# A dense output stage rebuilt from a ScalarE scale, a factor matmul and a VectorE sum, with part of it placed in an earlier gather stage

## The diff under test

In `g` the identity matmul goes; ScalarE multiplies the loaded rows by the rates, the factors are multiplied by the rates once for all nodes, and VectorE adds the factor matmul to the scaled rows. The first 30 quads are done in groups 18 to 48 of `c`, the other 68 in `g`. The making of the node rates goes from `e` to groups 9 to 16 of `c`; the two remaining layers of edge rates go from groups 20 and 30 to 5 and 7, and the bias rows from 10 to 3. The lookup matmuls in `c` use six banks instead of eight. Preparation semaphores are also merged (not shown).

```diff
+QC = 30
+Q0 = 18
...
         def c_tensor(pe):
...
+                    need(pe, "look_pick", t - 5)
+                    o = bank[t % 6][:, 0:HI]
...
+            def factors(q):
+                need(pe, "o_cT", q)
+                if q == 0:
+                    pe.wait_ge(S("n_scaled"), 1)
+                nc.tensor.transpose(bank[6][0:GT * CN, 0:P], node_factors(q), ident[:]).then_inc(S("o_tr"), 1)
+
+            def rows(q):
+                need(pe, "o_cT", q + 1)
+                need(pe, "o_row", q)
+                nc.tensor.matmul(bank[7][:], ccT[q % 4], DB[0:GT * CN, :, :].rearrange("p t f -> p (t f)"),
+                                 start=True, stop=True).then_inc(S("o_mm"), 1)
+            for g in range(NG):
+                look(g)
+                q = g - Q0
+                if 0 <= q < QC:
+                    factors(q)
+                if 0 <= q - 1 < QC:
+                    rows(q - 1)
...
+        def node_rows(a, q, frm, to):
+            for k in range(GT):
+                ins = nc.scalar.activation(to[:, k, :], frm[:, k * F:(k + 1) * F], ACT.Copy,
+                                           scale=alpha4[:, q * GT + k:q * GT + k + 1])
+            ins.then_inc(S("o_x"), 1)
+
+        def node_sum(v, q, to, b):
+            need(v, "o_mm", q + 1)
+            need(v, "o_x", q + 1)
+            v.tensor_tensor(to, b[:].rearrange("p (t f) -> p t f", f=F), to, ALU.add).then_inc(S("o_row"), 1)
...
         def c_vector(v):
...
-            extra = {10: rows_of_biases, 20: edge[1], 30: edge[2]}
+            node = rates_vector(v, 4, "n", cross, stat, alpha4, None, ntemps)
+
+            def scaled():
+                ch.link(v.tensor_tensor(cross[:, :, :], cross[:, :, :],
+                                        alpha4.unsqueeze(2).to_broadcast([P, NC, CN]), ALU.mult))
+                v.sem_inc(S("n_scaled"), 1)
+            extra = {3: rows_of_biases, 5: edge[1], 7: edge[2], 9: node[0], 11: node[1], 13: node[2], 15: node[3],
+                     16: scaled}
...
                 hid(g)
                 if g in extra:
                     extra[g]()
+                q = g - Q0 - 1
+                if 0 <= q < QC:
+                    node_sum(v, q, oq[q % 3], bank[7])
...
         def c_scalar(a):
...
             for g in range(NG + 1):
+                if g in extra:
+                    extra[g]()
                 if g < NG:
                     apply(g)
+                if 0 <= g - Q0 < QC:
+                    node(g - Q0)
                 if g:
                     copy(g - 1)
...
         def e_vector(v):
...
-                         (1, norm_var(v, "e"))], [lambda: x3_indices(v)] + rates_vector(v, 4, "n", cross, stat, alpha4, None, ntemp))
+                         (1, norm_var(v, "e"))], [lambda: x3_indices(v)])
...
         def g_tensor(pe):
...
-                nc.tensor.matmul(o, ident[:], dqf[:, q % DQ, :], start=True, stop=False)
-                nc.tensor.matmul(o, ecT[q % 4], DB[0:GT * CN, :, :].rearrange("p t f -> p (t f)"),
-                                 start=False, stop=True).then_inc(S("o_mm"), 1)
-            factors(0)
-            for q in range(NQD):
+                nc.tensor.matmul(bank[2 + q % 4][:], ecT[q % 4], DB[0:GT * CN, :, :].rearrange("p t f -> p (t f)"),
+                                 start=True, stop=True).then_inc(S("o_mm"), 1)
+            factors(QC)
+            for q in range(QC, NQD):
...
         def g_scalar(a):
-            for q in range(NQD):
+            for q in range(QC, NQD):
+                k = q - QC
                 need(a, "o_tr", q + 1)
                 need(a, "o_mm", q - 3)
                 nc.scalar.activation(ecT[q % 4], bank[q % 2][0:GT * CN, 0:P], ACT.Copy).then_inc(S("o_cT"), 1)
...
+                node_rows(a, q, dqf[:, k % DQ, :], oq[k % 4])
```

More of the change, by code:

```diff
@@ L196, in program @@
         est = sb("est", [P, NT, 2])
-        alpha4 = est[:, :, :].rearrange("p t n -> p (t n)")
         ecov = sb("ecov", [P, NT, CN])
@@ L217, in program @@
                 for t in (zf, Gf, blocks[4], blocks[5])]
+        alpha4 = xTf[:, 3 * GE:3 * GE + NC]
         hist = xTf[:, 4 * HI:5 * HI]
@@ L223, in program @@
         picked = msg[:, :, :, :].rearrange("p s t f -> p (s t f)").bitcast(BF16)[:, 0:GT * HI].rearrange("p (c n) -> p c n", n=HI)
-        etemp = cv[:, 0:4, 0:NT]
-        ntemp = [xTf[:, n * NC:(n + 1) * NC] for n in range(4)]
+        cvf = cv[:, :, :].rearrange("p n c -> p (n c)")
+        etemps = [cvf[:, n * NT:(n + 1) * NT] for n in range(4)]
+        ntemps = [cvf[:, 4 * NT + n * NC:4 * NT + (n + 1) * NC] for n in range(4)]
         ecT = [zf[0:GT * CN, n * P:(n + 1) * P] for n in range(4)]
+        oq = [t.rearrange("p (t f) -> p t f", f=F) for t in
+              [xTf[:, n * GE:(n + 1) * GE] for n in range(3)] + [Gf[:, 0:GE]]]
+        cdq = [dqf[:, 4, :], dqf[:, 5, :], Gf[:, 0:GE]]
+        ccT = [Gf[0:GT * CN, GE + n * P:GE + (n + 1) * P] for n in range(4)]
         hcT = [dqf[0:GT * CN, 4, n * P:(n + 1) * P] for n in range(4)]
@@ L368, in program @@
         REST = E - FULL * CH
+        PREP_PE = {name: n + 1 for n, name in enumerate(['endrows', 'degc', 'wt', 'bt', 'm3', 'wa', 'bb', 'hrow0'])}
+        PREP_DVE = {name: n + 1 for n, name in enumerate(['ends', 'links', 'tomake', 'biasc', 'attb', 'bcols'])}
         def prep_sync(sp):
@@ L442, in prep_tensor @@
             pe.wait_ge(S("shapes"), 8)
-            pe.wait_ge(S("ends"), 1)
+            pe.wait_ge(S("prep_dve"), PREP_DVE["ends"])
             nc.tensor.transpose(bank[5][0:NQ, 0:NQ], cv[0:NQ, 1, 0:1].to_broadcast([NQ, NQ]), ident[0:NQ, 0:NQ])
             nc.tensor.transpose(bank[5][0:NQ, P:P + NQ], cv[0:NQ, 1, CH - 1:CH].to_broadcast([NQ, NQ]),
-                                ident[0:NQ, 0:NQ]).then_inc(S("endrows"), 1)
-            pe.wait_ge(S("links"), 1)
+                                ident[0:NQ, 0:NQ]).then_inc(S("prep_pe"), 1)
+            pe.wait_ge(S("prep_dve"), PREP_DVE["links"])
             nc.tensor.matmul(bank[6][0:NQ, 0:1], linkf[0:NQ, :], cv[0:NQ, 6, CH - 1:CH], start=True, stop=True)
             nc.tensor.matmul(bank[6][0:NQ, 1:2], linkb[0:NQ, :], cv[0:NQ, 7, 0:1],
-                             start=True, stop=True).then_inc(S("degc"), 1)
-            pe.wait_ge(S("tomake"), 1)
+                             start=True, stop=True).then_inc(S("prep_pe"), 1)
+            pe.wait_ge(S("prep_dve"), PREP_DVE["tomake"])
             for m in range(5):
@@ L464, in prep_tensor @@
             nc.tensor.transpose(bank[0][:, 0:P], raw, ident[:])
-            nc.tensor.transpose(bank[0][:, P:2 * P], W3_s[:], ident[:]).then_inc(S("wt"), 1)
-            pe.wait_ge(S("biasc"), 1)
+            nc.tensor.transpose(bank[0][:, P:2 * P], W3_s[:], ident[:]).then_inc(S("prep_pe"), 1)
+            pe.wait_ge(S("prep_dve"), PREP_DVE["biasc"])
             for n in range(4):
                 ins = nc.tensor.transpose(bank[1][:, n * P:(n + 1) * P], biasc[:, n, :], ident[:])
-            ins.then_inc(S("bt"), 1)
-            nc.tensor.transpose(bank[7][:, 0:P], bias[:, 2, :], ident[:]).then_inc(S("m3"), 1)
-            pe.wait_ge(S("attb"), 1)
+            ins.then_inc(S("prep_pe"), 1)
+            nc.tensor.transpose(bank[7][:, 0:P], bias[:, 2, :], ident[:]).then_inc(S("prep_pe"), 1)
+            pe.wait_ge(S("prep_dve"), PREP_DVE["attb"])
             for n in range(2):
                 ins = nc.tensor.matmul(bank[2][:, n * P:(n + 1) * P], attb[:, n, :], W3T[:], start=True, stop=True)
-            ins.then_inc(S("wa"), 1)
-            pe.wait_ge(S("bcols"), 1)
+            ins.then_inc(S("prep_pe"), 1)
+            pe.wait_ge(S("prep_dve"), PREP_DVE["bcols"])
             for n in range(4):
                 ins = nc.tensor.matmul(bank[3][:, 4 * n:4 * n + 4], raw4[n], bT[:], start=True, stop=True)
-            ins.then_inc(S("bb"), 1)
+            ins.then_inc(S("prep_pe"), 1)
             pe.wait_ge(S("hcol"), 1)
-            nc.tensor.matmul(bank[4][:, 0:HW], hcol, W2x[:, 0:HW], start=True, stop=True).then_inc(S("hrow0"), 1)
+            nc.tensor.matmul(bank[4][:, 0:HW], hcol, W2x[:, 0:HW], start=True, stop=True).then_inc(S("prep_pe"), 1)
         rowsrc = [cv[:, 0, :], cv[:, 2, :], cv[:, 4, :], last, cv[:, 5, :]]
@@ L504, in prep_vector @@
             q = slice(0, NQ)
-            v.sem_inc(S("ends"), 1)
+            v.sem_inc(S("prep_dve"), 1)
             c.do(v.tensor_tensor(first[:], cv[:, 1, :], cv[:, 8, :], ALU.not_equal))
@@ L520, in prep_vector @@
                 c.do(v.tensor_scalar(to[:], frm[:], -1.0, BIG, ALU.add, ALU.mult))
-            v.wait_ge(S("endrows"), 1)
+            v.wait_ge(S("prep_pe"), PREP_PE["endrows"])
             c.do(v.scalar_tensor_tensor(linkf[q, :], bank[5][q, 0:NQ], cv[q, 1, CH - 1:CH], before[q, :],
@@ L534, in prep_vector @@
             c.hold()
-            v.sem_inc(S("links"), 1)
-            v.wait_ge(S("degc"), 1)
+            v.sem_inc(S("prep_dve"), 1)
+            v.wait_ge(S("prep_pe"), PREP_PE["degc"])
```

(151 more changed lines are left out.)

## The program it belongs to

```python
x = _layernorm(x + _L0_gnn_ref(x, src, dst, ...))
x = _layernorm(x + _L1_gnn_ref(x, edge_index, L1_gnn_W, L1_gnn_b))
x = _layernorm(x + _L2_gnn_ref(x, edge_index, edge_attr_64, ...))
x = _layernorm(x + _L3_gnn_ref(x, edge_index, L3_gnn_W, L3_gnn_att, L3_gnn_bias))
```

## The kernel as it stood

| | before |
|---|---|
| median of 3 runs | 3037.37 us |
| profiled execution, its own time | 3035.38 us |
| its span in the profile | 3033.6 us |
| busy: PE, DVE, POOL, ACT | 70%, 57%, 45%, 32% |
| mean granted TensorE clock | 0.644 |
| DMA, mean over the span | 136 GB/s |

### Its profile

One profiled execution on the slowest core, in us unless ns is written; L12 is line 12 of the kernel. 1 busy time (PEld: TensorE's weight loads), 2 busy tenths in 40 slices (PEclk: granted clock), 3 DMA queues, 4 the chain that ended last, 5 costly groups with the idle time before them and its releaser, 6 DMA issues.

```text
span 3033.6 us, 31015 instructions
## 1 busy us (share of the span) xinstructions
PE 2128.2 (70%) x7594; PEld 1274.7 (42%) x7594; DVE 1742.0 (57%) x6541; ACT 976.0 (32%) x2616; POOL 1371.0 (45%) x1388
## 2 busy tenths in 40 slices
PE   2676666776685434377477777999969999955664
PEld 1566666665573111166243333444422222233342
DVE  4433333334776656599477775888844344465563
ACT  0121112122573333255244444666630000022232
POOL 4555545651002666300455532666655444335655
PEclk9556556566555556555577778999975555555655
DMA  3334334444434545244366554333327777623331
GB/s 119 110 113 115 109 111 115 117 114 157 156 117 128 135 122 135 66 149 149 123 197 197 179 175 119 110 114 107 106 90 239 231 228 230 207 95 106 103 109 51
DMA packets 263542, 413.31 MB, mean 136 GB/s; under 512 B 81895, under 2 KB 98432, under 8 KB 263236
## 3 DMA queue, kind: packets, MB, share of 16 engines
q1 hardware_dynamic: 212404, 322.54, 34.0%
q0 software_dynamic: 43904, 75.95, 9.4%
q10 hardware_dynamic: 7056, 12.85, 1.1%
HBM read 232.59 MB, written 186.31 MB: 138 GB/s over the span
## 4 chain that ended last, share of the span: by engine, by line
DVE 18%; PE 17%; issue 9%; ACT 7%; another core or an unknown queue 5%; POOL 1%; DMA 1%; SPq 0%; POOLq 0%; DVEq 0%; ACTq 0%
PE bank L1832 6%; PE bank L1831 6%; DVE stats L657 4%; ACT outr L703 3%; DVE G L1127 2%; DVE big L1757 2%; DVE z L1409 2%; ACT big L1696 2%; DVE mv L666 2%; DVE z L1543 1%; PE bank L1822 1%; DVE z L1773 1%; ACT msg L1577 1%; DVE z L1551 1%
## 5 line engine op out<-in xcount | busy, mean ns | idle before, releaser
L641 POOL DMA_INDIRECT ring<-x_t,idx x392 | 373.7, 953 | 537.2 <-SPq L289 209.1
L641 POOL DMA_INDIRECT ring<-in_x_dram,idx x392 | 374.4, 955 | 329.9 <-DMA xd_e<-ring 169.8
L703 ACT ACTIVATE outr<-z,rn 128x128 f32<-128x128 f32 x784 | 322.7, 483 | 343.1 <-issue 117.3
L647 POOL DMA_INDIRECT x_t<-outr,idx x196 | 234.7, 1198 | 233.4 <-ACT outr L703 187.1
L641 POOL DMA_INDIRECT ring<-hidden_e,idx x196 | 190.6, 972 | 318.5 <-DVE idx L1305 261.2
L1127 DVE TENSOR_TENSOR_SCAN G<-cont,G,bank 64x512 f32<-64x512 uint8 (+1 forms) x192 | 241.7, 1259 | 82.8 <-PE bank L1190 33.8
L647 POOL DMA_INDIRECT out_dram<-outr,idx x196 | 193.6, 988 | 202.2 <-ACT outr L703 144.6
L916 PE MATMUL bank<-bT,msg 128*128 128x4 f32 x784 | 151.1, 316 | 187.4 <-issue 111.5
L1190 PE MATMUL bank<-ident,msg 128*64 128x128 f32 (+1 forms) x588 | 153.6, 416 | 164.2 <-DVE msg L1112 155.8
L1015 DVE COPY cross<-bank 128x32 f32<-128x32 f32 x49 | 9.4, 191 | 408.4 <-remote 224.9
L916 PEld LDWEIGHTS bank<-bT,msg 128*128 128x128 f32 x784 | 148.9, 283 | 198.8 <-issue 113.3
(11 more groups left out here) (381 smaller groups left out, 4492.0 us busy)
## 6 DMA issues: line engine op xcount, KB each, us to landing
hT<-in_x_dram SPq DMA_DIRECT2D x194, 256.0 KB
x_t<-outr SPq DMA_DIRECT2D x98, 256.0 KB
x_e<-outr SPq DMA_DIRECT2D x98, 256.0 KB
xload<-x_e SPq DMA_DIRECT2D x98, 256.0 KB
out_dram<-xT SPq DMA_DIRECT2D x97, 256.0 KB
x_t<-xload SPq DMA_DIRECT2D x48, 512.0 KB, 3.4
xsrc_e<-ring SPq DMA_DIRECT2D x49, 256.0 KB
xd_e<-ring ACTq DMA_DIRECT2D x49, 256.0 KB
```

Of the source, the lines that this page charges most:

```text
L641: nc.gpsimd.indirect_dma_start(to(c), None, table, bass.IndirectOffsetOnAxis(ap=idx[:, kind, (g + 1) * GT + c:(g + 1) * GT + c + 1].bitcas ...
L647: nc.gpsimd.indirect_dma_start(table, bass.IndirectOffsetOnAxis(ap=idx[:, kind, (g + 1) * GT + c:(g + 1) * GT + c + 1].bitcast(U32), axis= ...
L703: ins = nc.scalar.activation(to[:, k, :], frm[:, k, :], ACT.Identity, bias=sc[:, k, 1:2], scale=sc[:, k, 0:1])
```

## Measured

New time over old: 1.0281, so slower.

The changed kernel takes 3118.42 us (median of 10 runs, 3109.95 to 3140.93), against 3038.19 us before (10 runs as well): a ratio of 1.0281, with a 95% interval of 1.0252 to 1.0310. It is slower. The profiled execution took 3132.43 us, with a span of 3130.6 us at a mean granted TensorE clock of 0.633.

The account below looks back on a forecast made before the run. The prediction took stage `g` as bound by TensorE, with GpSimd's gathers next. Its terms, -118 in `g`, +36 in `c` and -25 in `e`, sum to -107 us, giving 2930 us, between 2885 and 2978 us.

Parts of the forecast that it names:

- The step that failed: In `c`, 30 quads add about 2.4 us of TensorE and 0.7 us of VectorE per group, mostly into idle time: 8 us.
- The way to the other side: Quad chain stretches 30 groups of `c` by 3 us, rates cost 40, `g` stays 370: about 3137 us; chance of slower 0.04.
- The node rates: In `c`, some 35 us of linked VectorE work ahead of the indices GpSimd waits for; about 28 us shows.
- Stage `e`: Loses the same 35 us of VectorE work, of which about 25 us had stretched the stage.
- `g`: Bound by TensorE; without the identity matmul and with 68 quads it was to take 285 us, a gain of about 118 us.
- the pace of the gathers: Next limit in `g`: 196 GpSimd gathers take 251 us, with DMA close behind at about 235 us at full share.

## Afterwards

### Why the prediction was wrong

The forecast was 2930 us and the kernel took 3118 us. The step that failed is the one that put 30 quads of the dense output (a quad is 512 of its rows) into the stage `c` and let the idle time of the engines take most of them in, for 8 us. In the changed kernel they cost `c` 188.9 us: it took 524.8 us, and 335.9 us in the same kernel without quads in `c`. The main cause is what that step left out, the order of SyncE's program in `c`. SyncE issues all of that stage's loads and stores one after the other, and an issue that waits holds up all behind it. The change put a quad's load, with a wait until ScalarE has scaled an earlier quad's rows, and a quad's store, with a wait for VectorE's sum, ahead of the next group's index load. The index load then could start only near the end of the group, its 5 us of landing lay bare, and a group took about 12.4 us instead of 5.9. In the trace the load's wait is the one that held. In all the stage grew from 328.4 to 524.8 us. Two runs show the cause. With the quad's load issued two groups later and its store one group later in that program, and all the work kept, the stage took 343.6 us and the kernel 2952.1 us, a ratio of 0.9709 to before. And in the kernel before, a store moved one group earlier, with no other edit, made the stage 481.2 us long and the kernel 3196 us.

The Trainium skill, on its page Perfetto Trace Analysis, section DMA Instruction — HWDGE (DVE, Sync), says that the issuing sequencer itself sits out a DMA's semaphore wait and is free for the next instruction only when the issue is done. The trace agrees: four issues follow each other from 1250.74 to 1252.53 us, the first right behind the end of ScalarE's rows at 1250.72. The Trainium skill, on the same page, section Roofline, says that low use of both matmuls and memory bandwidth points to dependencies. Here too the trace agrees: in the slow part of `c` TensorE was busy 40% and DMA moved 106 GB/s, less than before the change (129 GB/s).

Point by point, as the forecast had it:

- The quads' TensorE and VectorE work in `c` was to go mostly into idle time, for 8 us. As to engines this was right: with SyncE's order mended the stage is 343.6 us, against 335.9 us with the same rates and no quads. The step failed because it added up engines' work for a group and never asked in which order SyncE waits. The way to the other side that the forecast named, a chain of TensorE, ScalarE and VectorE at 3 us a group, had the right form, but the wrong member: it was SyncE's queue, and it cost twice as much (6.5 us a group). That this way came to 3137 us, close to the measured 3118, is luck: it also had the node rates at 40 us and `g` at 370 us, which took 7.5 and 301.8 us.
- The node rates were to cost `c` about 28 us. With the edge rates moved and the six banks they cost 7.5 us: 335.9 us without quads against 328.4 us. Why so little is not shown; VectorE was idle for 107 of the stage's 336 us, which is room to catch up in.
- Stage `e` was to lose 35 us of VectorE work and gain 25 us by that. It gained 16.7 us; VectorE's busy time in it fell by 27.6 us, from 249.3 to 221.7.
- `g` was to fall by 118 us, to the pace of the gathers with DMA close behind. It fell by 85.5 us, to 301.8 us. TensorE was busy all the time before, but the next limit was near: with all 98 quads left in `g` in the new form the stage still took 380.4 us, with TensorE busy 59%, for ScalarE waited 233.5 us for stores to free one of four buffers. In the trace these stores stand in SyncE's program behind a load that waits for the group's dot products, so this too is a loop through SyncE. Seven buffers made that 309.2 us. So the new form alone was worth 7 us there, and it needed buffers to be worth 78. With 68 quads the four buffers cost only about 8 us (296.6 against 288.5). What holds that shorter stage above the 251 us of gathers stays open. With all 98 quads it is not traffic, since leaving half of the dense output's stores out changed nothing (309.8 against 309.2 us).

With the order mended, the terms come to +15 in `c`, -22 in `e` and -91 in `g`, where the forecast had +36, -25 and -118, and the time, 2952 us, lands within the range that was given. In part that is luck too: `c` was judged 21 us too dear and the gain in `g` 27 us too large, and the two nearly cancel.

### What to carry to other kernels

Before work is added to a pipelined stage, write down the issuing engine's program for one group in order and ask of each wait which group it waits for: a new wait on the current group, ahead of the next group's load, turns a pipeline into a loop of latencies, whatever room the engines have. In a trace this shows as a long wait "for a DMA" that is itself small; look then at when it was issued, and at what stands ahead of it in its queue. When the bounding engine is relieved, count the buffers behind the next one as well, and look at when the stores that free them are issued.

### What the hardware showed that was not expected

The index load, 512 bf16 values copied to all partitions, is small, and yet the compare that waits for it began 5.0 us after the load's issue began in one group of the changed kernel (1252.09 to 1257.06), and 4.0 us after it in the kernel before with a store one group earlier (1200.37 to 1204.35).

A DMA share of 0.75 or so was not a sign of a limit: `g` had 0.73 while TensorE was full before the change, 0.76 in the new form with all 98 quads and four buffers, and 0.81 with seven, where the same loads and stores went at 281 instead of 232 GB/s and the stage fell from 380.4 to 309.2 us.

TensorE's granted clock in the second part of `c` was 0.54 in the slow form and 0.63 with the mended order, for nearly the same instructions (300 and 304 matmul records), between its levels of 1.2 GHz (0.50) and 2.4 GHz (1.00).
